# Selective scan in a fused attention, state-space and feed-forward kernel: GpSimd takes the two softplus additions of a group

**Profiler page.** How to read it: one execution, slowest core, us unless ns; L and a number is a source line. 1 busy time by engine, 2 the same in 40 slices (tenths; PEclk the granted TensorE clock), 3 DMA queues, 4 the chain that set the end, 5 groups by cost and what they waited for, 6 DMA issues and landing times. The chain is left out here.

```text
span 2217.7 us, 28426 instructions
## 1 busy us (share of the span) xinstructions
PE 1849.9 (83%) x8877; PEld 1430.0 (64%) x8910; DVE 1684.8 (76%) x2139; ACT 1217.8 (55%) x2617; POOL 1164.5 (53%) x601
## 2 busy tenths in 40 slices
PE   5899999989999975889789898989898873577776
PEld 4777888878888854666667676767667652233443
DVE  5555455564445546999999999999999995898886
ACT  2333333333333448685847668586767654666665
POOL 3221121221121118898968979797888991344443
PEclk9899999999999988999999999999999997799889
DMA  7000000000000101020201102020201304000000
GB/s 260 20 20 20 19 19 20 37 19 19 19 19 19 76 4 76 3 77 0 80 0 42 40 7 73 2 79 1 77 3 42 114 0 180 0 15 14 14 14 20
DMA packets 27423, 86.59 MB, mean 39 GB/s; under 512 B 4408, under 2 KB 5696, under 8 KB 23616
## 3 DMA queue, kind: packets, MB, share of 16 engines
q1 hardware_dynamic: 27328, 85.45, 10.8%
HBM read 80.98 MB, written 4.46 MB: 39 GB/s over the span
## 5 line engine op out<-in xcount | busy, mean ns | idle before, releaser
L938 POOL TENSOR_TENSOR hs<-duT,bc 128x1024 f32<-128x1024 f32 x256 | 597.7, 2359 | 31.7 <-PE psY L1276 30.0
L1276 PE MATMUL psY<-hs,half_ident 128*128 128x256 f32 x2048 | 501.6, 398 | 123.1 <-DVE hs L1035 123.0
L1276 PEld LDWEIGHTS psY<-hs,half_ident 128*128 128x128 f32 x2048 | 402.8, 199 | 209.5 <-DVE hs L1035 142.5
L1128 ACT ACTIVATE psA<-dtT,decay 128x252 f32<-128x252 f32 x1024 | 423.5, 459 | 0.2
L1027 DVE TENSOR_TENSOR_SCAN psA<-psA,hs 128x1024 f32<-128x1024 f32 x160 | 365.7, 2286 | 14.4 <-ACT psA L1128 8.9
L355 DVE TENSOR_REDUCE nmax<-psS 128x2 f32<-128x512 f32 x128 | 88.3, 690 | 273.9 <-PE psS L604 273.4
L472 ACT ACTIVATE prob<-psS,nmax 128x256 f32<-128x256 f32 x256 | 107.2, 470 | 311.9 <-DVE nmax L355 311.9
L955 POOL TENSOR_TENSOR hs<-hs,bc 128x1024 f32<-128x1024 f32 x96 | 231.9, 2416 | 85.5 <-DVE hs L1027 85.5
L242 POOL COPY qblk<-qT 32x512 f32<-32x512 f32 x64 | 38.8, 606 | 395.8 <-DVE qT L348 393.8
L1298 PE MATMUL psP<-xnT,winT 128*128 128x256 f32 x928 | 214.9, 385 | 5.1 <-DVE uT L1014 2.7
L1027 DVE TENSOR_TENSOR_SCAN hs<-psA,hs 128x1024 f32<-128x1024 f32 x96 | 218.8, 2279 | 0.0
(11 more groups left out here) (232 smaller groups left out, 3320.8 us busy)
## 6 DMA issues: line engine op xcount, KB each, us to landing
bc<-ssm_rows SPq DMA_DIRECT2D x64, 512.0 KB, 4.1
ctx_raw<-in_ctxT SPq DMA_DIRECT2D x16, 1024.0 KB, 4.7
w_raw<-in_w SPq DMA_DIRECT2D x2, 4096.0 KB, 18.4
xres<-in_x SPq DMA_DIRECT2D x4, 1024.0 KB, 15.2
winT<-in_win SPq DMA_DIRECT2D x1, 4096.0 KB, 12.4
winT<-in_w SPq DMA_DIRECT2D x1, 4096.0 KB, 15.7
out_x<-out_row SPq DMA_DIRECT2D x16, 256.0 KB, 2.0
wkv_raw<-in_wkvT SPq DMA_DIRECT2D x2, 1024.0 KB, 10.7
```

The costliest lines, as they stand in the source:

```text
L938: pool.tensor_tensor(hs[:, s % RING], duT[:, s // 4, :].unsqueeze(1).to_broadcast([P, NQ, TG]), bc[:, 0, q * NQ:(q + 1) * NQ, :], ALU.mult ...
L1128: ins = act.activation(psA[:, s % 2, n, :, 1:L], d, ACT.Exp, scale=decay[:, k, m:m + 1])
L1276: ins = pe.matmul(psY[:, k % 2, 0:TG], half[:], hs[:, s % RING, n, :], start=False, stop=(SUMMED.index(s) % 4 == 3 and n == NQ - 1))
```

**Old kernel.**

- median of 3 runs: 2224.54 us (2214.5 to 2233.07)
- profiled execution: 2219.52 us, span 2217.7 us
- VectorE busy, whole span: 1684.8 us (76%)
- GpSimd busy, whole span: 1164.5 us (53%)
- ScalarE busy, whole span: 1217.8 us (55%)
- decays of the scan stage, first to last start: 841.9 to 1826.4 us
- busy in 1193 to 1308 us (115 us): VectorE 107.07, GpSimd 100.81, TensorE 99.44, ScalarE 81.06
- busy in 1308 to 1423 us (115 us): VectorE 109.95, TensorE 103.80, GpSimd 99.44, ScalarE 82.49

**Reference program.**

```python
xz = jnp.einsum('bld,ed->ble', xn, in_proj_w)
x_inner, z = jnp.split(xz, 2, axis=-1)
xc = _silu(causal_conv4(x_inner) + conv_b)
x_ssm = jnp.einsum('bld,ed->ble', xc, x_proj_w)
dt = jax.nn.softplus(x_ssm[..., -1:] * dt_w[:, 0] + dt_b)
B_p, C_p = x_ssm[..., :STATE], x_ssm[..., STATE:2 * STATE]
A = -jnp.exp(A_log)

def step(h, inp):
    dt_t, B_t, C_t, u_t = inp
    dA = jnp.exp(dt_t[..., None] * A)
    h = dA * h + (dt_t * u_t)[..., None] * B_t[:, None, :]
    y_t = jnp.sum(h * C_t[:, None, :], axis=-1) + D_param * u_t
    return (h, y_t)
...
y = y * _silu(z)
return jnp.einsum('ble,de->bld', y, out_proj_w) + residual
```

**Change tried.** The two additions of softplus move from VectorE to GpSimd. GpSimd makes the first half ahead of its drive of slot 29 and the second ahead of its drive of slot 4 of the group itself (slot 10 in the first group), and for the very first group ahead of everything else. ScalarE's four parts of the first half move from slots 22 to 25 to slots 21 to 24, and of the second half the first two parts from 27 and 28 to 28 and 29. Operands and sizes stay.

```diff
-DSLOT = [[22, 23, 24, 25], [27, 28, 30, 31]]
-SSLOT = [27, SLOTS + 1]
+DSLOT = [[21, 22, 23, 24], [28, 29, 30, 31]]
+SSLOT = [29, SLOTS + 4]
...
@@ gpsimd
+            def softplus(g, half):
+
+                r = HALF[half]
+                pool.wait_ge(soft_made, 2 * g + half + 1)
+                pool.tensor_tensor(dtT[:, r, :], dtT[:, r, :], log1p, ALU.add).then_inc(dt_made, 1)
+
...
             def group(g, p, before=True, after=True):
                 for s in range(SLOTS):
+                    if after and s == SSLOT[0]:
+                        softplus(g + 1, 0)
+                    if s + SLOTS == SSLOT[1] + (type(g) is int and g == 0 and OFFSET):
+                        softplus(g, 1)
                     if s and s in DUSLOT:
                         inputs(g, DUSLOT.index(s), p)
                     drive(g, s)
...
+            softplus(0, 0)
             inputs(0, 0, 0)
             group(0, 0, before=False)
@@ vector
-            def softplus(g, half):
-
-                r = HALF[half]
-                dve.wait_ge(soft_made, 2 * g + half + 1)
-                dve.tensor_tensor(dtT[:, r, :], dtT[:, r, :], log1p, ALU.add).then_inc(dt_made, 1)
-
...
-                if s == SSLOT[0]:
-                    softplus(g, 0)
-                if s == SSLOT[1] + (first0 and OFFSET):
-                    softplus(g, 1)
...
-            softplus(0, 0)
             finish_z(0, NP - 1, 0, True)
```

**Effect.** New time over old: 1.0097, so slower.

The changed kernel takes 2236.93 us (median of 4 runs, 2236.14 to 2251.61) against 2219.52 us in the same measurement before; the ratio is 1.0097, 95% interval 1.0049 to 1.0144. It is slower by about 1%, where 2203 us, 1% faster, was forecast. The profiled execution has a span of 2235.6 us, 17.9 us over the one before.

The account below looks back on a forecast made before the run. VectorE was taken to bound the scan stage; of 5.8 us a group shed, about 2.7 us were kept after GpSimd's and ScalarE's lateness: 8 x 2.7 = 22 us, 2224.5 - 22 = 2203 us, between 2180 and 2224.

Parts of the forecast that it names:

- VectorE sets the pace, so what it sheds is time won: Scan stage: VectorE, busy 93 to 96% in two windows, sets the pace while GpSimd has idle time.
- the term of 5.8 us a group: VectorE's additions leaving the scan stage: ten took 30.3 us, 3.0 us each, counted as 5.8 us a group.
- the 46 us that were named as the ceiling: Case of GpSimd never late in the scan stage: all 46 us come, 2178 us.
- priced at 0.5 us a group: ScalarE's earlier parts of softplus may hold a scan for another 0.5 us.
- The size of what VectorE sheds: VectorE's additions at 3.0 us each; excess over one of 1.92 us read as standing still beside GpSimd.
- The wait of GpSimd: Before slot 29's drive, from about 1329 us, GpSimd waits for ScalarE's Relu until about 1334 us.
- That sum: GpSimd from near 1338.5 us to slot 4's drive end: 16.5 + 4.8 + 2.6 + 2.4, near 1365 us.
- The size of the deduction: GpSimd late by 1 to 3 us, ScalarE's parts 0.5 us: about 2.7 of 5.8 us a group kept.
- The way to the other side: GpSimd limits each group's last quarter; late drives and read-outs cost say 7 us: 10 us lost, 2234 us.
- slower by over 1%: Outcome class for the whole kernel's time, given a chance of 0.13.

**Why the prediction was wrong.**

What was done: the two additions of softplus of each group went from VectorE to GpSimd, and ScalarE's parts of it moved by a slot. The kernel became 1.0% slower (2236.93 us, ratio 1.0097) where 1% faster was forecast (2203 us, between 2180 and 2224).

**The main cause of the loss is one wait.** GpSimd's first addition stood ahead of its drive of slot 29, where ScalarE's Relu was not made yet, so GpSimd stood still 5.5 to 5.7 us in each of the seven groups that prepare a next one, and with it every drive and read-out behind. In the stage, 860 to 1830 us, TensorE, which sums in order, waited 59.2 us for read-outs of GpSimd, a wait not listed before; the z projection behind the sums came late, ScalarE's tanh waited for it (39.4 us, 11.4 before), and its decays behind the tanh held the scans (51.6 us, 8.9 before; about 16 us of it, 2.3 in each of seven groups, come from ScalarE's own moved parts). With that addition two slots later, and nothing else changed, the kernel took 2214.48 us, ratio 0.9989. The move of ScalarE's parts is the smaller part: alone it gave a ratio of 1.0029, and with the parts put back but the additions on GpSimd the ratio was 1.0118.

**"VectorE sets the pace, so what it sheds is time won" was the step that failed.** It was the term of 5.8 us a group, 46 us in all. With the wait in slot 29 gone (the same addition two slots later) and no addition left on VectorE, the kernel was no faster than the one before, as far as can be told: ratio 0.9989, interval 0.9966 to 1.0012. The step was read from windows of 115 us, nearly a whole group, where GpSimd is busy 86 to 88% and ScalarE 70 to 72%. In the 43.8 us in which softplus is made ScalarE is busy 41.42 us and GpSimd 42.31 us, and VectorE's freed time turned into waits for decays there. Leaving out ScalarE's logarithm as well, with its table loads, brought the ratio to 0.9806, while the same omission with the additions on VectorE gave 0.9984. In that form the move is worth 40.7 us; but the additions stood longer in that kernel, 44.7 us for all sixteen, so this does not confirm the 46 us that were named as the ceiling.

**ScalarE's moved parts were priced at 0.5 us a group and cost 2.3 us where they lie.** With them the tanh of the z gate, two table loads and the logarithm stand in a row between two decays, and the way from scan 24 to scan 26 takes 8.57 us instead of 6.24 (means of five groups). It does so in each of the four kernels with the moved parts and the logarithm, and in none of the other four. The first addition, gone from VectorE, freed 2.6 us just behind it, in slots 26 and 27 (7.13 us instead of 9.74); the two nearly cancel.

**The size of what VectorE sheds was read too high.** It was put at 5.8 us a group from a mean of 3.03 us. One of those ten additions took 12.31 us; the other nine average (30.3 - 12.3) / 9 = 2.0 us, so a usual group sheds 4.0 us.

**The wait of GpSimd was forecast nearly right, and its way to the end wrong.** Its wait for the Relu was put at 5 us (1329 to 1334 us); it was 5.7. It was then followed only through the drives, to scans that would wait 1 to 3 us for the drive of slot 4. That sum has an error: three read-outs (slots 25, 28 and 30) lie on the way, not two, 2.4 us more. In the changed kernel 28.5 us pass from the end of the drive of slot 29 to the end of that of slot 4, where the sum has 26.3. Still VectorE waited for drives for only 1.7 us from 860 to 1830 us. The read-outs behind the same wait were counted as GpSimd's time, but nobody who waits for them was looked up; TensorE does, and behind it ScalarE, which had no slack to take it.

**The size of the deduction was met by luck.** The forecast took 5.8 - 2.7 = 3.1 us a group off for lateness. Between the changed kernel and the one with the addition two slots later lie 1.1%, 24 us, 3.0 us a group: nearly the same amount, by another way. What failed to come was the gain from which it was taken.

**The way to the other side was named, and given too little.** Late drives and read-outs of GpSimd that hold scans and gates were priced at 7 us a group and 2234 us, as the strongest way to end slower, and "slower by over 1%" had a chance of 0.13. The kernel took 2236.93 us. That the two times are so close is partly luck: the 7 us were a guess, and 2234 was counted from 2224.5 us, while the kernel before has 2219.52 us in the same measurement, so 10 us of loss were named and 17.4 measured. What made this the likelier case, three engines over 94% busy in those 43.8 us, could be had from one more window.

**Left open.** The addition in slot 31 together with ScalarE's parts in their old slots was not run; how much of the missing gain the order of the parts holds back, and how much ScalarE's load, is therefore not known. How often an addition of VectorE stands as long as 12.31 us in runs without a profile is not known either; one of 11.61 us stands in the profile of the kernel with only ScalarE's parts moved. The kernel with the addition in slot 31 and the profile before differ by 6.6 us in span, and that one stall may be most of it.

**What to carry to other kernels.**

Before work is moved off the busiest engine, take each engine's busy time in the slots where that work lies, not in the period of the loop: an engine busy 70% of the period may be busy 95% there, as ScalarE was, and then the freed time becomes a wait for it. In an in-order engine an instruction goes where its input is already made: the same addition two slots later was worth 1.1%, since everything queued behind it, for whomever, shares its wait. A wait with nothing urgent behind it is cheap: with the first addition back on VectorE GpSimd still stood 34.3 us for the second, and TensorE's waits for read-outs fell from 59.2 to 16.3 us. Relieving one of two nearly equally full engines was worth 0.1 or 0.2% and relieving both 1.9%, so a change that measures as neutral is worth trying again once its partner is relieved.

**What the runs showed of the hardware.**

An instruction of VectorE that reads both operands from SBUF stood still while GpSimd worked, and could lose the turn several times. The same addition takes 1.22 us at 840.04 us of the kernel before, where GpSimd is idle, and 1.6 to 3.1 us in fourteen of the fifteen other places, where GpSimd works. In one it took 12.31 us:

```profile
1096.63 4.70 POOL L938 TENSOR_TENSOR hs<-duT,bc 128x1024 f32<-128x1024 f32 x2
...
1099.30 12.31 DVE L1020 TENSOR_TENSOR dtT<-dtT,log1p 128x1024 f32<-128x1024 f32 x1
1101.27 2.37 POOL L955 TENSOR_TENSOR hs<-hs,bc 128x1024 f32<-128x1024 f32 x1
1103.56 6.97 POOL L938 TENSOR_TENSOR hs<-duT,bc 128x1024 f32<-128x1024 f32 x3
```

It ends at 1111.61 us, 1.1 us after the last of four further instructions of GpSimd that began while it stood; scans, with one operand in PSUM, stay between 2.27 and 2.30 us in all 256 slots. The Trainium skill, page "SBUF — State Buffer", section "SBUF: two separate sides", says that the two engines share a pair of ports under an exclusive lock, held for a whole instruction, when VectorE has two SBUF inputs; the trace agrees, and shows beyond it that the loser can be passed over four times in a row.

The logarithm cost ScalarE over three times its own length: a table load of 1283 ns before and another behind it, around 1.06 us of work, 3.6 us for each half. The Trainium skill, page "ScalarE: Activation LUTs", section "What ACT_TABLE_LOAD costs", gives the same 1283 ns and a drain of 1380 ns more for a switch. The trace of the changed kernel shows the load (1.28 us) but no such gap: a load that begins at 1358.06 us, right behind the decays, is followed by the logarithm at 1359.36 us.

```profile
1358.06 1.28 ACT L1187 ACT_TABLE_LOAD   x1
...
1359.36 1.06 ACT L1187 ACTIVATE log1p<-log1p 128x1024 f32<-128x1024 f32 x1
...
1360.49 1.28 ACT L1128 ACT_TABLE_LOAD   x1
```
